# A graph network on one core: the small memsets between indirect DMAs on GpSimd are taken out of six stages

## Chip, core and metric

The kernel runs on one NeuronCore of a Trainium2 chip. The metric is the device time of one execution in microseconds (us), as the median of several executions. The engines are called as in the profile: PE is TensorE (matmuls; PEld is its weight load), DVE is VectorE, ACT is ScalarE, POOL is GpSimd, SP is SyncE, which here only issues DMAs. A semaphore is a counter that one engine or DMA raises and another waits for.

## What is computed

Four graph layers over 6250 nodes and 100000 edges, each added to the node features x. Cut to what matters:

```python
edge_index = stack([src, dst])
x = x + gin(relu(layernorm(x)), edge_index, ...)                        # two convolutions
x = x + attention(relu(layernorm(x)), edge_attr3_2x32, src, dst, ...)   # per-edge softmax, segment max and sums
x = x + tent_conv(relu(layernorm(x)), edge_attr_2, weight, edge_index)
x = x + spline_layers(relu(layernorm(x)), edge_index, edge_attr_3, ...) # table rows picked per edge, summed per node
```

Every layer picks a row per edge and sums over the edges of a node: `jax.ops.segment_sum(x[src], dst, num_segments=N)`.

## The kernel before

Edges are sorted first, once by source and once by destination, into slots. A slot belongs to one of 104 groups of 8 tiles of 128 edges (`G = 104`, `T = 8`); the sort works through 98 such groups (`NE // T`). After the sort every stage is a loop over groups. The stages run one after the other, with a barrier of all engines between them, in this order: the sort (`place_phase`, scatters rows by their source slot), the turn (`turn_phase`, reads those rows, computes on them and scatters them by destination slot), the first sum, the second sum (`second_sum_phase`, gathers node rows; beside it `PairTable` makes a large table on PE and ACT), the scores (`score_phase`), the messages (`message_phase`), the tent (`tent_phase`) and the last gather (`spline_phase`).

**GpSimd's part.** In each of these stages except the first sum, POOL issues the indirect DMAs and does nothing else: eight for a group, one per tile of 128 rows. Five stages do so through `gather` (L1757, the DMA is L1764), the sort at L699 and the turn at L948. Before a group, POOL waits until what it needs is there: in the second sum, the scores, the tent and the last gather `indices.ready`, which DVE raises when it has copied the indices of that group (L1739, L1744); in the turn `joined`, which ACT raises when it has filled in the rows (L934); in the sort `placed`, `headed` and `brought`. Within a group, before tile 0 and tile 4, `Landings.pace` makes it wait until the same half of the group before has landed. DVE copies the indices three groups ahead, so POOL can issue for at most that many groups more than DVE has begun.

**The memsets.** `Spare` (L133) holds a tile of 128 x 8 x 192 f32 that nothing reads. After every odd tile POOL clears one eighth of it (`clear`, L155) and raises `cleared`; before tile 0 and tile 4 `again` (L146) waits for the clears of one half group earlier. So a group has 8 DMAs and 4 memsets. The messages do the same gathers without `Spare`. The clears are thus in the sort, the turn, the second sum, the scores, the tent and the last gather: 4 in each of 98 + 5 x 104 = 618 groups.

**What the other engines do with a group.** PE, DVE and ACT hand the group on to one another by semaphores, and it is PE's that the prediction speaks of:

- sort: PE ranks a group (L632 to L639) and raises `ranked`; DVE waits for it before L603 and ends with `placed`.
- turn: PE transposes (L905, raises `turned`), ACT copies (L926), PE picks (L912, raises `picked`), ACT joins (L934, raises `joined`), and PE sums (L917, raises `summed`) for DVE (L886).
- tent: PE transposes (L1976), ACT copies (L1961), PE picks (L1982, raises `picked`), DVE waits for it before L1946 and later copies the next indices (L1744); PE sums (L1988).
- last gather: DVE copies indices (L1739), waits for `summed` of two groups before, makes the one-hot tile (L268), multiplies (L2027) and reduces (L2030); PE sums (L2106) and raises `summed`.

The loops of the last gather, word for word:

```python
indices.put(dve, g + 3, (b + 3) % 4)

dve.wait_ge(summed, g)
one_hot(dve, hot16[b2][:], column.of[:], k.lo_s[:, tiles(g)]).then_inc(hot, 1)
gathered.wait(dve, b, i + 1)
dve.wait_ge(weighed, g + 1)
corners.sum(dve, c, got[b], weight[b2], prod[b2], msg[b2]).then_inc(based, 1)
```

## Time and profile before

| | us |
|---|---|
| median of 3 runs | 11930.78 |
| lowest and highest of them | 11922.58 and 11940.91 |
| span of the profiled execution | 11956.6 |

| engine, of the span | busy us |
|---|---|
| PE | 5851.1 (49%) |
| DVE | 6365.8 (53%) |
| ACT | 3375.5 (28%) |
| POOL | 6265.8 (52%) |

The profile is of one execution; the page gives its span and no other time of it, and the span is 25.8 us above the median. Busy time is the sum of an engine's instructions; the time in which an engine waits for a semaphore is idle time. No engine is busy for much more than half of the span. A DMA that POOL issues counts as busy on POOL while it is being issued, not while its data moves. In a timeline, a line gives the start, the duration, the engine and line, and in brackets how long the engine was idle before and what ended that as far as the profile can infer it; "issue" stands for nothing that it shows.

### The profile page before, as it was taken

The page shows a single profiled execution, that of the slowest core. Times are in us where ns is not written, and L with a number is a line of the kernel's source. Part 1 is how long each engine was busy: PE and PEld are TensorE (multiplying, and loading weights), DVE is VectorE, ACT ScalarE, POOL GpSimd, SP SyncE. Part 2 cuts the span into 40 slices and gives each one's busy share as a digit, 9 for nine tenths or more (in the row PEclk, how much of TensorE's full clock was granted, in tenths as well). Part 3 has the DMA queues.
Part 4 walks back from the last instruction along what each step waited for, and adds up shares of the span by engine and source line. Part 5 has one row for each costly group of instructions (what it writes and reads, how often), then busy time and mean ns, then how long its engine had stood idle before and what let it go on. Part 6 is the DMA issues. An engine that isn't in the chain of part 4 may idle for free. (4 is left out here: it accounts for less than half of the span.)

```text
span 11956.6 us, 144077 instructions
## 1 busy us (share of the span) xinstructions
PE 5851.1 (49%) x32456; PEld 4649.4 (39%) x32585; DVE 6365.8 (53%) x16741; ACT 3375.5 (28%) x7561; POOL 6265.8 (52%) x8257
## 2 busy tenths in 40 slices
PE   4223244434566566566666466666433333742222
PEld 2111133333444344355555466666333333422222
DVE  6444555554311111366666788888455555654555
ACT  0000022222133333111111477777312111321111
POOL 3767566663155555255555344444055565046665
PEclk8555565655566666565656555555655555865555
DMA  6331222222555555122223699999111112876666
GB/s 192 111 110 57 60 56 58 58 57 66 169 190 190 183 190 175 34 67 67 67 66 66 262 350 349 350 350 351 73 38 38 38 38 37 296 256 199 194 199 180
DMA packets 894565, 1760.03 MB, mean 147 GB/s; under 512 B 486979, under 2 KB 487288, under 8 KB 889897
## 3 DMA queue, kind: packets, MB, share of 16 engines
q0 software_dynamic: 317952, 1023.05, 27.3%
q1 hardware_dynamic: 537384, 598.27, 15.0%
q10 hardware_dynamic: 39168, 138.04, 2.9%
q8 instruction: 23, 0.38, 0.0%
q14 instruction: 38, 0.30, 0.0%
HBM read 1150.36 MB, written 611.50 MB: 147 GB/s over the span
## 5 line engine op out<-in xcount | busy, mean ns | idle before, releaser
L1764 POOL DMA_INDIRECT got<-corners,now x1664 | 1599.6, 961 | 1835.4 <-issue 1064.2
L1764 POOL DMA_INDIRECT got<-node_rows,now x1664 | 1602.6, 963 | 1713.3 <-issue 1334.6
L1764 POOL DMA_INDIRECT got<-patches,now x832 | 795.8, 956 | 899.5 <-issue 603.1
L948 POOL DMA_INDIRECT d_rows<-row x832 | 836.0, 1005 | 533.7 <-issue 522.6
L1670 PE MATMUL made_p<-weights,turned 64*128 64x320 f32 x2450 | 795.4, 648 | 559.2 <-ACT z L1694 295.4
L2567 PE MATMUL sum_p<-msg_s,hot_s 128*128 128x64 f32 x3328 | 737.3, 423 | 595.4 <-DVE msg_s L2022 595.4
L699 POOL DMA_INDIRECT s_rows<-row_now,pos_i x784 | 756.6, 965 | 379.5 <-issue 372.0
L2567 PEld LDWEIGHTS sum_p<-msg_s,hot_s 128*128 128x128 f32 x3328 | 717.7, 332 | 604.3 <-DVE msg_s L2022 604.3
L2106 PE MATMUL acc_p<-msg,hot_s 128*128 128x32 f32 x1664 | 376.2, 402 | 1004.5 <-DVE msg L2030 785.1
L1812 DVE TENSOR_TENSOR a<-a,sum_p 128x64 f32 x832 | 183.5, 221 | 1244.0 <-remote 785.5
L1694 ACT COPY z<-made_p 128x384 f32<-128x384 f32 x1225 | 526.4, 489 | 973.0 <-DMA d_rows<-row 516.7
L1670 PEld LDWEIGHTS made_p<-weights,turned 64*128 64x128 f32 x2450 | 457.7, 262 | 830.5 <-ACT z L1694 407.8
L2106 PEld LDWEIGHTS acc_p<-msg,hot_s 128*128 128x128 f32 x1664 | 362.7, 330 | 1018.8 <-issue 1018.8
L155 POOL MEMSET spare<- 128x192 f32 x2472 | 694.1, 281 | 0.9
L268 DVE TENSOR_TENSOR hot<-column,lo_s 128x1024 bf16<-128x1024 bf16 x312 | 215.2, 690 | 673.9 <-DMA got<-node_rows,now 645.2
L2016 DVE TENSOR_TENSOR got<-got,weight 128x512 f32<-128x512 f32 x832 | 518.7, 684 | 58.3 <-PE sum_p L2567 19.5
L2092 ACT CAST hot_s<-hot 128x1024 f32<-128x1024 bf16 x104 | 212.4, 2042 | 1148.1 <-DVE hot L268 898.8
L886 DVE TENSOR_TENSOR sums<-sums,sum_p 128x126 f32 x832 | 237.9, 286 | 557.6 <-DMA d_rows<-empty 320.0
L2681 ACT ACTIVATE prod<-prod,below,alpha 128x32 f32<-128x32 f32 x1664 | 516.4, 398 | 0.0
L912 PE MATMUL feat_p<-h,turned_s 128*128 x832 | 122.1, 264 | 770.3 <-ACT turned_s L926 694.5
L632 PE MATMUL rank_p<-one,before 128*128 128x400 bf16 x98 | 48.8, 498 | 858.2 <-DVE one L417 697.2
L1961 ACT COPY turned_s<-turned_p 128x1024 bf16<-128x1024 bf16 x104 | 105.3, 1012 | 1265.1 <-remote 717.2
(424 smaller groups left out, 15148.1 us busy)
## 6 DMA issues: line engine op xcount, KB each, us to landing
corners<-z SPq DMA_DIRECT2D x245, 960.0 KB
corners<-z SPq DMA_DIRECT2D x98, 864.0 KB
d_rows<-empty ACTq DMA_DIRECT2D x32, 1586.0 KB
row<-d_rows SPq DMA_DIRECT2D x104, 488.0 KB
corners<-z SPq DMA_DIRECT2D x49, 672.0 KB
s_rows<-empty ACTq DMA_DIRECT2D x32, 962.0 KB
row<-s_rows SPq DMA_DIRECT2D x104, 296.0 KB
got<-node_rows,now POOLq DMA_INDIRECT x1664
```

The source lines that it names most:

```text
L155: pool.memset(self.of[:, t, :], 0.0).then_inc(self.cleared, 1)
L268: return dve.tensor_tensor(out, column16, mid(lo, LO), ALU.is_equal)
L699: pool.indirect_dma_start(out=s_rows, out_offset=bass.IndirectOffsetOnAxis(ap=pos_i[b][:, t, 0:1], axis=0), in_=row_now[b][:, t, :], in_of ...
L886: c.after(dve.tensor_tensor(to, to, part(1 - b2, t), ALU.add))
L948: pool.indirect_dma_start(out=d_rows, out_offset=bass.IndirectOffsetOnAxis(ap=to[:, t, DPOS:DPOS + 1], axis=0), in_=row[b][:, t, :], in_of ...
L1670: nc.tensor.matmul(self.made_p[s % self.BANKS][:, 0:self.col], self.turned[rows, :], self.weights[rows, q * self.col:(q + 1) * self.col], ...
L1694: self.k.nc.scalar.copy(to, of).then_inc(self.out, 1)
L1764: pool.indirect_dma_start(out=to[b][:, t, :], out_offset=None, in_=table, in_offset=bass.IndirectOffsetOnAxis(ap=indices.now[b][:, t:t + 1 ...
L2016: m = dve.tensor_tensor(v, v, last(weights[:, now, 2 * n:2 * n + 2], C), ALU.mult)
L2106: m = nc.tensor.matmul(at_block(acc, now[t]), hot_s[b2][:, t, :], msg[b2][:, t, :], start=False, stop=False)
L2567: m = nc.tensor.matmul(sum_p[b2][:, t, :], hot_s[b2][:, t, :], msg_s[b2][:, n, t, :], start=n == 0, stop=n == 1)
L2681: m = nc.scalar.activation(at[:, n, :], at[:, n, :], ACT.Exp, bias=below[b2][:, n:n + 1], scale=alpha[b2][:, n:n + 1])
```

## The change

It takes out the class `Spare` and every use of it: the memset after each odd tile, the two semaphores, and the wait before tile 0 and tile 4. The indirect DMAs, their order, and their `pace` waits stay as they are. Nothing else is changed; the messages are untouched.

```diff
-class Spare:
-    WIDTH = 192
-
-    def __init__(self, k, ph):
-        self.of = sb(k, ph, "spare", [LO, T, self.WIDTH])
-        self.cleared, self.seen = ph.sems("cleared", "spared")
-
-    def begin(self, pool):
-        pool.sem_inc(self.cleared, T // 2)
-
-    def again(self, pool, g, t):
-        if t % (T // 2) == 0:
-            pool.sem_inc(self.seen, 1)
-            pool.wait_ge(self.cleared, g * (T // 2) + (t + T // 2) // 2)
-            pool.sem_inc(self.seen, 1)
-
-    def clear(self, pool, t):
-        if t % 2 == 1:
-            pool.memset(self.of[:, t, :], 0.0).then_inc(self.cleared, 1)
...
-def gather(pool, to, table, indices, i, b, gathered, half=None, spare=None):
+def gather(pool, to, table, indices, i, b, gathered, half=None):
     for t in range(T):
...
         gathered.pace(pool, i, b, t)
-        if spare is not None:
-            spare.again(pool, i * len(to) + b, t)
         pool.indirect_dma_start(out=to[b][:, t, :], out_offset=None, in_=table,
...
-        if spare is not None:
-            spare.clear(pool, t)
...
-        spare = Spare(k, ph)
...
-                spare.begin(pool)
...
-                        gather(pool, got, table, indices, i, b, gathered, spare=spare)
+                        gather(pool, got, table, indices, i, b, gathered)
```

In the sort and in the turn the same three calls go from around their own indirect DMA. POOL's instructions of one group in the turn, before the change (a semaphore is printed here by the name under which its number was first used, so the names of the waits say little):

```order
L948 DMA d_rows<-row 106496x122 [waits scattered3a_1137]
L948 DMA d_rows<-row 106496x122
L155 MEMSET spare 128x192
L948 DMA d_rows<-row 106496x122 x2
L155 MEMSET spare 128x192
L150 REGISTER_ALU
L948 DMA d_rows<-row 106496x122 [waits cleared_1141,scattered3b_1138]
L948 DMA d_rows<-row 106496x122
L155 MEMSET spare 128x192
L948 DMA d_rows<-row 106496x122 x2
L155 MEMSET spare 128x192
```

The same group with the change, where the DMA's line is 916:

```order
L916 DMA d_rows<-row 106496x122 [waits scattered3a_1101]
L916 DMA d_rows<-row 106496x122 x3
L916 DMA d_rows<-row 106496x122 [waits scattered3b_1102]
L916 DMA d_rows<-row 106496x122 x3
```

Four memsets and the wait on `cleared` are gone, and nothing has changed places. The last gather, POOL, one group before:

```order
L150 ISA [waits cleared_472,brought0_464]
L1764 DMA got<-corners,now 128x640 [waits scattered2b_1136]
L1764 DMA got<-corners,now 128x640
L155 MEMSET spare 128x192
L1764 DMA got<-corners,now 128x640 x2
L155 MEMSET spare 128x192
L150 REGISTER_ALU [waits brought1_465]
L1764 DMA got<-corners,now 128x640 [waits scattered2b_1136]
L1764 DMA got<-corners,now 128x640
L155 MEMSET spare 128x192
L1764 DMA got<-corners,now 128x640 x2
L155 MEMSET spare 128x192
```

and with the change:

```order
L1729 DMA got<-corners,now 128x640 [waits scattered1b_1098,brought0_464]
L1729 DMA got<-corners,now 128x640 x3
L1729 DMA got<-corners,now 128x640 [waits brought1_465]
L1729 DMA got<-corners,now 128x640 x3
```

Here too only the memsets and their wait are gone; what POOL waits for at tiles 0 and 4 is the landing of the half before and, at tile 0, the indices.

## Rows read from the trace of the kernel before

**Rows 1.** The page, busy times: us (share of the span) xinstructions

```profile
PE 5851.1 (49%) x32456; PEld 4649.4 (39%) x32585; DVE 6365.8 (53%) x16741; ACT 3375.5 (28%) x7561; POOL 6265.8 (52%) x8257
```

**Rows 2.** The page, groups by cost: the memsets: busy us, mean ns | idle before

```profile
L155 POOL MEMSET spare<- 128x192 f32 x2472 | 694.1, 281 | 0.9
```

**Rows 3.** Windows of second sum, messages: length; PE, PEld, DVE, ACT, POOL busy; clock; DMA

```profile
3236.00:4791.00 1555.00, 956.38 (x4934) 619.13 (x4934) 271.78 (x1046) 531.09 (x1250) 906.13 (x1247) 0.67 0.53 184
...
6667.00:8363.00 1696.00, 1088.48 (x5693) 1074.84 (x5693) 1394.93 (x3570) 1222.99 (x3652) 808.94 (x832) 0.50 0.92 352
```

**Rows 4.** Timeline of POOL in the last gather: start us, us, what [idle before]

```profile
11594.16 0.95 POOL L1764 DMA_INDIRECT got<-corners,now  x1 [11.87 <-issue]
11595.42 0.95 POOL L1764 DMA_INDIRECT got<-corners,now  x1 [0.30 <-issue]
11596.36 0.28 POOL L155 MEMSET spare<- 128x192 f32 x1
11596.80 0.95 POOL L1764 DMA_INDIRECT got<-corners,now  x1 [0.16 <-issue]
...
11636.00 0.28 POOL L155 MEMSET spare<- 128x192 f32 x1
11647.85 0.95 POOL L1764 DMA_INDIRECT got<-corners,now  x1 [11.57 <-issue]
```

**Rows 5.** Timeline of the messages, POOL: a gather right after another

```profile
7321.83 0.94 POOL L1764 DMA_INDIRECT got<-corners,now  x1 [0.30 <-issue]
```

**Rows 6.** Timelines of PE and DVE in the last gather, same stretch as rows 4

```profile
11606.45 3.61 PE L2106 MATMUL acc_p<-msg,hot_s 128*128 128x32 f32 x16 [3.07 <-issue]
...
11613.86 0.16 DVE L1739 COPY now<-spline_i 128x8 int32 x1
11639.91 0.69 DVE L268 TENSOR_TENSOR hot<-column,lo_s 128x1024 bf16<-128x1024 bf16 x1 [25.90 <-DMA got<-node_rows,now]
...
11646.53 0.16 DVE L1739 COPY now<-spline_i 128x8 int32 x1
```

**Rows 7.** Timeline of the sort: PE, POOL, DVE

```profile
702.24 1.82 PE L639 MATMUL rank_p<-one,ones 128*128 128x500 bf16 x7
...
719.34 0.27 POOL L155 MEMSET spare<- 128x192 f32 x1
720.53 1.00 DVE L603 TENSOR_TENSOR rank_p<-rank_p,run 128x800 f32<-128x800 f32 x1 [19.91 <-issue]
```

**Rows 8.** Timelines of PE, ACT and POOL in the turn

```profile
1698.11 1.15 PE L912 MATMUL feat_p<-h,turned_s 128*128 x8 [1.19 <-ACT turned_s L926]
...
1703.77 0.72 PE L905 MATMUL turned_p<-ident,hot 128*128 128x128 bf16 x8
...
1701.69 0.80 ACT L934 CAST row<-feat_p 128x768 bf16<-128x768 f32 x1 [1.56 <-remote]
1717.77 1.01 ACT L926 COPY turned_s<-turned_p 128x1024 bf16<-128x1024 bf16 x1 [15.28 <-DMA blocks<-found_i]
...
1694.39 0.98 POOL L948 DMA_INDIRECT d_rows<-row  x1 [7.31 <-issue]
...
1715.70 0.31 POOL L155 MEMSET spare<- 128x192 f32 x1
1722.91 0.98 POOL L948 DMA_INDIRECT d_rows<-row  x1 [6.90 <-issue]
```

**Rows 9.** Timelines of PE, DVE and POOL in the tent

```profile
9517.72 1.09 PE L1982 MATMUL here_p<-t,turned_s 128*128 x8 [1.19 <-issue]
...
9503.74 0.18 DVE L1946 TENSOR_TENSOR uvw<-head_s,there 128x24 f32<-128x24 f32 x1 [0.93 <-PE here_p L1982]
...
9525.06 0.18 DVE L1946 TENSOR_TENSOR uvw<-head_s,there 128x24 f32<-128x24 f32 x1 [7.22 <-DMA weights<-slim_w]
...
9522.70 0.27 POOL L155 MEMSET spare<- 128x192 f32 x1
9531.26 0.95 POOL L1764 DMA_INDIRECT got<-patches,now  x1 [8.29 <-issue]
```

More of the change, by code:

```diff
@@ L696, in _ @@
                         for t in range(T):
-                            spare.again(pool, i * 2 + b, t)
                             scattered.pace(pool, i, b, t)
@@ L836, in part @@
             return sum_p[b][:, t // 4, (t % 4) * (K3 + 1):(t % 4 + 1) * (K3 + 1)]
-        spare = Spare(k, ph)
         with nc.Block() as block:
@@ L937, in _ @@
             def _(pool):
-                spare.begin(pool)
                 with pool.Fori(0, QUADS) as i:
@@ L945, in _ @@
                         for t in range(T):
-                            spare.again(pool, i * 4 + b, t)
                             scattered.pace(pool, i, b, t)
@@ L951, in _ @@
                                 oob_is_err=False).then_inc(scattered.landing(b, t), 16)
-                            spare.clear(pool, t)
                 for b in range(4):
@@ L1761, in gather @@
         gathered.pace(pool, i, b, t)
-        if spare is not None:
-            spare.again(pool, i * len(to) + b, t)
         pool.indirect_dma_start(out=to[b][:, t, :], out_offset=None, in_=table,
                                 in_offset=bass.IndirectOffsetOnAxis(ap=indices.now[b][:, t:t + 1], axis=0)).then_inc(gathered.landing(b, t), 16)
-        if spare is not None:
-            spare.clear(pool, t)
 def second_sum_phase(k, table, dest, making):
@@ L1782, in second_sum_phase @@
         other = PairTable(k, ph, *making)
-        spare = Spare(k, ph)
         with nc.Block() as block:
@@ L1786, in _ @@
             def _(pool):
-                spare.begin(pool)
                 with pool.Fori(0, QUADS) as i:
@@ L1901, in cells @@
             tent.cells(dve, c, head[:, :, UV:UVW], head[:, :, NODE], tent_i[:])
-        spare = Spare(k, ph)
         with nc.Block() as block:
@@ L1906, in _ @@
             def _(pool):
-                spare.begin(pool)
                 with pool.Fori(0, QUADS) as i:
@@ L1912, in _ @@
                         pool.sem_inc(seen, 1)
-                        gather(pool, got, table, indices, i, b, gathered, spare=spare)
+                        gather(pool, got, table, indices, i, b, gathered)
             @block.vector
@@ L2051, in spline_phase @@
         corners = Corners(C)
-        spare = Spare(k, ph)
         with nc.Block() as block:
@@ L2055, in _ @@
             def _(pool):
-                spare.begin(pool)
                 with pool.Fori(0, QUADS) as i:
@@ L2061, in _ @@
                         pool.sem_inc(seen, 1)
-                        gather(pool, got, conv.table, indices, i, b, gathered, spare=spare)
+                        gather(pool, got, conv.table, indices, i, b, gathered)
             @block.vector
@@ L2176, in per_head @@
             return x[:].rearrange("p t (h f) -> p t h f", h=HEADS)
-        spare = Spare(k, ph)
         with nc.Block() as block:
@@ L2191, in _ @@
                 nc.gpsimd.iota(row_i[:], pattern=[[1, 1]], base=0, channel_multiplier=1).then_inc(prepared, 1)
-                spare.begin(pool)
                 with pool.Fori(0, QUADS) as i:
@@ L2197, in _ @@
                         pool.sem_inc(seen, 1)
-                        gather(pool, got, table, indices, i, b, gathered, spare=spare)
+                        gather(pool, got, table, indices, i, b, gathered)
             @block.vector
```

## The prediction

> **What bounds the kernel now.** I read the busy times, the groups by cost, the windows of the stages, and then timelines of POOL, PE, DVE and ACT side by side in four stages.
>
> The busy times show no engine over 53% of the span [rows 1], so an average names no bound. The windows show what else two of the stages do: the second sum has PE busy for 956 of 1555 us and ACT for 531, with the table it makes; the messages have DVE busy for 1395 of 1696 us [rows 3]. In the other stages POOL is the busiest engine, and its timeline has a pattern: it issues without a pause for some groups, then stands idle. In the last gather such a run is four groups, 11594.16 to 11636.28, and then 11.57 us of idle [rows 4]; in the turn it is two groups, 1694.39 to 1716.01, and 6.90 us [rows 8]; in the tent two groups and 8.29 us [rows 9].
>
> What ends these runs is seen on the other engines. In the last gather the sixteen matmuls that DVE needs for its L268 (the sum of two groups before) end at 11610.06, and DVE's last instruction at 11614.02. DVE then starts L268 at 11639.91, after 25.90 us of idle, which is 3.6 us after POOL stopped [rows 4, 6]. (The profile names a gather as what ended it, but one of a table that this stage doesn't read; in the code the only wait ahead of L268 is the one for `summed`.) DVE's index copy at 11646.53 then lets POOL go on at 11647.85. In the sort PE ends the ranking at 704.06, and DVE's L603 starts at 720.53, 0.9 us after POOL stopped [rows 7]. In the turn the transpose ends at 1704.49, ACT's copy of it starts at 1717.77, 1.8 us after POOL stopped [rows 8]. In the tent the pick ends at 9518.81, and DVE's L1946 starts at 9525.06, 2.1 us after POOL stopped [rows 9]. So a signal that PE gives while POOL issues one indirect DMA after another can arrive 6 to 30 us late, and it arrives 1 to 4 us after POOL stops. Not every one is late: in the tent the signal of the first group of a run has L1946 starting at 9503.74, after only 0.93 us of idle [rows 9], and in the turn the pick that ends at 1699.26 releases ACT's L934 at 1701.69, 2.4 us late, within POOL's run [rows 8]. Those are what lets a run be two groups long.
>
> A second reading of these rows weakens this. The Trainium skill (Perfetto Trace Analysis, summary of the profiler window per engine type) says that a TensorE instruction's end is estimated, and that the propagation of its semaphore isn't in the profile. By that rule the matmuls themselves might end late, the runs would have nothing to do with it, and the sum would be that of the first rival. Against this speaks that in all four places the waiting engine starts within 4 us of POOL's stop.
>
> **The change, part by part.**
>
> *The clears themselves.* There are 2472, and their 694.1 us of busy time [rows 2] is not what they cost. A DMA that follows a DMA starts 1.26 us after it; one that has a clear in between starts 1.38 us after it, since the clear fills a time in which the profile otherwise has POOL idle (0.30 us before a DMA, none before the clear, 0.16 us behind it) [rows 4]. The same 0.30 us stands between gathers that never had clears [rows 5]. So a clear costs 0.12 us, a group 0.48 us (10.56 down to 10.08), and all 618 groups 297 us. All of that lies inside POOL's runs.
>
> *The wait on `cleared`.* The clears it waits for lie half a group back and have ended; POOL shows no idle time for it. Nothing.
>
> *What the clears do beside that.* They take POOL off the indirect DMAs for 0.4 us in every 2.6 us. Does that help PE's signals through? No row shows it directly, so this term is bounded from both sides. At the one end nothing changes in the length of the runs. At the other end the signals that arrive within a run today come only when it ends. The prices of that:
>
> - Turn. Two groups take 28.5 us today (1694.39 to 1722.91) [rows 8]. If the pick's signal waits for POOL's stop, POOL pauses after the first group for 1.8 us (the lag after a stop), 0.8 us (ACT's L934) and about 1.2 us to the next DMA (as from the index copy's end, 11646.69, to 11647.85) [rows 4, 6, 8]: some 4 us per pair of groups.
> - Tent. A pair takes 2 x 10.6 + 8.3 = 29.5 us [rows 9]. If the first group's signal is late too, the groups run singly: 2 x (10.1 + 8.3) = 36.8 us, 7.3 us more.
> - Sort and last gather. Four groups and a pause are 4 x 10.56 + 11.6 = 53.8 us, 13.5 per group. With runs of three, 3 x 10.1 + 11.6 = 41.9, or 14.0 per group: 0.5 us more in each of 202 groups. With runs of four as now, 0.5 us less.
> - Second sum and scores: no price of their own; PE's other work paces part of the groups [rows 3], so I count half of the gain.
>
> I take the middle, half of the runs cut, since the rows are near neither end: signals within a run arrive, but some late. Turn: 26 of 52 pairs x 4 = +104, minus 50 for the clears, +54. Tent: 26 x 7.3 = +190, minus 25 for the pairs that stay, +165. Sort and last gather: 0. Second sum and scores: 2 x 104 x 0.48 / 2 = -50. First sum, messages, tables, dense stages: untouched, 0. Sum: +169 us on the profiled 11956.6, whose span is 25.8 us above the median; against the median **12100 us**.
>
> The ends: every run cut gives +158 in the turn, +380 in the tent, +101 in sort and last gather, and nothing gained elsewhere, +639, or 12570. None cut and every clear paid back gives -297, or 11634.
>
> **The rivals.**
>
> *POOL's pace decides (faster).* The runs keep their lengths and every pause its own: each pause begins when POOL stops, so a shorter run moves all behind it forward. This is the straight reading of rows 4 to 9, and nothing in the trace contradicts it. With all of it 11634; with half of it in the second sum and the scores 11684. It decides as soon as fewer than about one run in four is cut: at a quarter, the turn gives +52 - 50, the tent +95 - 37, the sort and the last gather -49, and second sum and scores -50, in sum -39. Chance 0.30.
>
> *Both cancel (same).* Some quarter to a third of the runs is cut, or the pauses grow by what the runs lose: a signal is late by a time of its own, and DVE's work between two runs is the same. Within 24 us of 11931. Chance 0.10.
>
> *The gathers' landing sets the pace.* Without clears POOL may reach `pace` before the half before has landed. In the messages, where groups have no clears and DMA engines are busy for 0.92 of the time, POOL's gathers still follow at 0.30 us [rows 3, 5], so I give this no chance of its own; it would make the gain zero in the last gather, 50 us.
>
> *The change doesn't do what it says.* It removes the memsets and their waits and nothing else, as the instruction lists show; no chance.
>
> **How the numbers follow.** Forecast 0.60, first rival 0.30, second 0.10. A measurement of this kernel can tell about 0.2%, 24 us, from no change. The forecast's own range is 11960 to 12450; the full 12570 asks for every run to be cut and I leave it out. Down to 11680 it takes in the first rival but for its last 50 us. So 11680 to 12450, with 0.60 slower, 0.10 same, 0.30 faster.
>
> **What the next profile would show.** If right: no L155, gathers 1.26 us apart everywhere, the tent's runs of two groups partly broken into single groups and the turn's with a pause of about 4 us in them, with more idle time on POOL in both than before, and the second sum and the scores slightly shorter. If the first rival is right, each of the six stages is shorter by up to 50 us (the sort 47) and the pauses are 11.6, 6.9 and 8.3 us as now. The forecast is wrong if the tent and the turn aren't longer than now.

## The result, and the profile after

The changed kernel takes 12056.95 us, the median of 4 runs (12047.11 to 12068.57), beside 11926.68 us of the kernel before, the median of 4 runs (11890.57 to 11940.91). The ratio is 1.0124, with a 95% interval of 1.0105 to 1.0142: slower, by 1.2%. The profiled execution took 12062.57 us, with a span of 12060.8 us, 104 us longer than that of before.

The page of the changed kernel, busy times and the gathers' groups (busy us, mean ns | idle before):

```profile
PE 5806.3 (48%) x32456; PEld 4635.9 (38%) x32585; DVE 6326.9 (52%) x16741; ACT 3368.2 (28%) x7561; POOL 5609.8 (47%) x5785
...
L1729 POOL DMA_INDIRECT got<-patches,now x832 | 804.5, 967 | 984.6 <-DVE now L1711 742.7 <-issue 235.7 <-DMA got<-patches,now 6.2
```

POOL is busy for 656 us less than in [rows 1], nearly all of it the memsets of [rows 2], and the kernel is longer all the same. So POOL stands idle for some 760 us more. The clock isn't it: the mean granted clock of PE is 0.578 before and 0.579 after.

Windows of the seven stages with indirect DMAs, each from its first to its last one (columns as in rows 3), changed kernel: sort, turn, second sum, scores, messages, tent, last gather:

```profile
166.00:1410.00 1244.00, 347.02 (x1248) 157.90 (x1248) 576.63 (x1458) 35.40 (x192) 753.82 (x784) 0.58 0.28 89
1459.00:2913.00 1454.00, 579.69 (x3308) 514.66 (x3307) 772.54 (x2590) 398.14 (x515) 839.66 (x832) 0.59 0.20 55
3284.00:4861.00 1577.00, 913.90 (x4916) 604.42 (x4917) 269.19 (x1036) 524.98 (x1250) 794.14 (x832) 0.67 0.52 181
5022.00:6685.00 1663.00, 1014.66 (x6828) 820.24 (x6926) 955.04 (x2324) 297.55 (x630) 811.66 (x832) 0.60 0.25 64
6796.00:8493.00 1697.00, 1089.12 (x5696) 1075.56 (x5696) 1396.75 (x3574) 1224.04 (x3653) 815.43 (x832) 0.50 0.92 352
8778.00:10282.00 1504.00, 581.97 (x3217) 516.30 (x3217) 839.54 (x3226) 294.43 (x202) 804.46 (x832) 0.50 0.17 38
10663.00:12024.00 1361.00, 371.31 (x1643) 356.75 (x1644) 688.64 (x726) 222.16 (x207) 788.87 (x832) 0.50 0.65 199
```

From the first to the last indirect DMA, worked out from the traces in the same way, the stages took before: 1217.9, 1434.5, 1554.5, 1615.3, 1695.7, 1522.4 and 1367.4 us. After: 1244.2, 1453.5, 1576.7, 1662.9, 1696.4, 1503.1 and 1360.7. The sort lost 26 us, the turn 19, the second sum 22, the scores 48; the messages, which never had clears, stand still; the tent gained 19 and the last gather 7. That is +90 of the +104. Each of these is one execution of either kernel; the first two experiments below give every stage a second one.

Timelines of the last gather, changed kernel, one run of POOL of four groups: POOL, then PE, then DVE:

```profile
11171.76 0.95 POOL L1729 DMA_INDIRECT got<-corners,now  x1 [13.14 <-DVE now L1706]
11173.02 0.95 POOL L1729 DMA_INDIRECT got<-corners,now  x1 [0.30 <-issue]
...
11210.64 0.95 POOL L1729 DMA_INDIRECT got<-corners,now  x1 [0.30 <-issue]
11224.67 0.95 POOL L1729 DMA_INDIRECT got<-corners,now  x1 [13.07 <-DVE now L1706]
...
11192.26 3.62 PE L2063 MATMUL acc_p<-msg,hot_s 128*128 128x32 f32 x16 [4.34 <-issue]
...
11216.98 0.69 DVE L243 TENSOR_TENSOR hot<-column,lo_s 128x1024 bf16<-128x1024 bf16 x1 [24.78 <-DMA got<-node_rows,now]
...
11223.60 0.16 DVE L1706 COPY now<-spline_i 128x8 int32 x1
```

This is the view in which the result can be read. Before, POOL's run began at 11594.16 and DVE's `hot` started at 11639.91, 45.75 us later [rows 4, 6]. Now they are 11171.76 and 11216.98, 45.22 us. POOL, however, stopped 42.1 us after its run's start before, and 39.8 us now: it stops 2.3 us sooner and the signal that DVE waits for comes 0.5 us sooner. Most of the rest went into the pause, 13.07 us where it was 11.57. (A run is here and below what POOL issues without a pause of over 2.5 us.)

The turn shows the same: POOL's run starts at 1639.98 and ACT's copy at 1663.19, 23.21 us later; before, 23.38 us (1694.39 and 1717.77) [rows 8]. From one run's start to the next it is 28.04 us after and 28.52 before.

```profile
1639.98 0.98 POOL L916 DMA_INDIRECT d_rows<-row  x1 [7.53 <-issue]
...
1668.02 1.12 POOL L916 DMA_INDIRECT d_rows<-row  x1 [7.32 <-ACT row L904]
...
1663.19 1.01 ACT L896 COPY turned_s<-turned_p 128x1024 bf16<-128x1024 bf16 x1 [16.52 <-DMA blocks<-found_i]
```

And the tent, POOL and DVE:

```profile
9067.08 0.95 POOL L1729 DMA_INDIRECT got<-patches,now  x1 [8.91 <-DVE now L1711]
9096.03 0.95 POOL L1729 DMA_INDIRECT got<-patches,now  x1 [8.91 <-DVE now L1711]
...
9090.18 0.18 DVE L1905 TENSOR_TENSOR uvw<-head_s,there 128x24 f32<-128x24 f32 x1 [11.38 <-PE here_p L1941]
9099.37 0.18 DVE L1905 TENSOR_TENSOR uvw<-head_s,there 128x24 f32<-128x24 f32 x1 [0.91 <-PE here_p L1941]
```

The release comes 23.10 us after the run's start (9067.08 to 9090.18), for 16 DMAs as in the turn. The runs are still two groups long (49 of 51 are), and within a run the first group's signal still gets through, after 0.91 us as before [rows 9]. The forecast's largest term, the tent's runs cut into single groups, is not there.

The sort is different. Its lines, first one of the kernel before (the start of the run that ends in [rows 7]), then three of the changed kernel:

```profile
677.05 0.96 POOL L699 DMA_INDIRECT s_rows<-row_now,pos_i  x1 [6.45 <-issue]
```

```profile
571.88 0.96 POOL L671 DMA_INDIRECT s_rows<-row_now,pos_i  x1 [9.32 <-issue]
...
617.12 1.00 DVE L577 TENSOR_TENSOR rank_p<-rank_p,run 128x800 f32<-128x800 f32 x1 [17.42 <-remote]
...
623.04 0.96 POOL L671 DMA_INDIRECT s_rows<-row_now,pos_i  x1 [10.94 <-issue]
```

Before, the release stood 43.5 us after the run's start (677.05 to 720.53); now it is 45.2, though POOL stops some 2 us sooner. Over all runs of four groups the medians are 43.0 us (12 runs) and 45.1 (20 runs). So in the sort the signal itself comes later without the clears.

Is it the data that comes later? The DMA view of the same 54 us of the last gather, in 40 slices of 1.35 us, before (from 11594) and after (from 11171.6):

```profile
DMA  0687878878787786987888788788978860000000
GB/s 0 125 201 258 266 224 262 250 239 269 216 250 258 269 231 197 338 239 186 296 235 235 273 258 243 243 231 254 277 205 266 243 224 8 0 0 0 0 0 0
```

```profile
DMA  0587878887987887798878878888888200000000
GB/s 0 155 201 220 326 220 288 262 258 254 269 258 254 254 284 250 239 292 258 285 239 258 281 239 254 258 262 254 266 266 273 91 0 0 0 0 0 0 0 0
```

The transfers end in slice 34 before and in slice 32 after, some 44.7 and 42.5 us from the run's start by the last packet. They keep step with POOL, 2.2 us sooner, and PE's signal does not. So in this stage neither POOL's stop nor the landing of the data sets the time at which PE's signal gets through.

### The profile page after: what moved, and what is told of

It reads as the page before. It is cut to its first block and busy times, and to the rows that moved or that the text cites. A ratio compares the mean times of both kernels' runs of the same rounds, so it can differ in the third digit from the quotient of the medians.

```text
span 12060.8 us, 137891 instructions
## 1 busy us (share of the span) xinstructions
PE 5806.3 (48%) x32456; PEld 4635.9 (38%) x32585; DVE 6326.9 (52%) x16741; ACT 3368.2 (28%) x7561; POOL 5609.8 (47%) x5785
## 5 line engine op out<-in xcount | busy, mean ns | idle before, releaser
L1637 PE MATMUL made_p<-weights,turned 64*128 64x320 f32 x2450 | 753.7, 632 | 625.3 <-ACT z L1661 329.9
L887 PE MATMUL sum_p<-basis,hot_s 128*128 128x126 f32 x1664 | 382.3, 423 | 79.2 <-ACT hot_s L898 66.1
```

The lines of the kernel that those rows point to most:

```text
L887: m = nc.tensor.matmul(part(b2, t), hot_s[b2][:, t, :], basis[b2][:, t, :], start=True, stop=True)
L1637: nc.tensor.matmul(self.made_p[s % self.BANKS][:, 0:self.col], self.turned[rows, :], self.weights[rows, q * self.col:(q + 1) * self.col], ...
```

## The experiments

Each time is compared with the kernel before on the same chip. There the kernel before took 11925 to 11940 us (medians), but for the chip of e10 and e11, where it took 11737; so the ratios are what to compare.

| kernel | DMAs apart in the last gather, us | ratio | 95% interval |
|---|---|---|---|
| changed kernel, no clears | 1.25 | 1.0124 | 1.0105 to 1.0142 |
| e3, clears of 8 elements | 1.26 | 1.0286 | 1.0273 to 1.0300 |
| e4, no memset, semaphore kept | 1.25 | 1.0192 | 1.0177 to 1.0207 |
| before, clears of 192 | 1.32 | 1 | |
| e5_w384 | 1.40 | 0.9557 | 0.9529 to 0.9585 |
| e8_w480 | 1.44 | 0.9293 | 0.9274 to 0.9312 |
| e7, four of 576 at the group's end | 1.50 | 0.9362 | 0.9343 to 0.9382 |
| e5_w576 | 1.48 | 0.9123 | 0.9101 to 0.9145 |
| e9, iota of 576 | 1.50 | 0.9140 | 0.9120 to 0.9161 |
| e11_w768 | 1.56 | 0.9455 | 0.9436 to 0.9474 |
| e10, a width for each stage | 1.43 (by stage, 1.43 to 1.53) | 0.9013 | 0.8998 to 0.9029 |
| e12, each width lower | 1.42 (by stage, 1.42 to 1.52) | 0.9043 | 0.9026 to 0.9061 |

The distance is a mean over neighbouring indirect DMAs, from start to start, without the pauses over 0.7 us. In the last gather two of them with a clear between take 2 x 0.95 of DMA, 0.30 and 0.16 idle and the clear itself, so 2.36 us plus the clear, halved; without a clear, or with one under 0.2 us, it is 1.25 to 1.26. For e7 it is an average over a group. Other stages are wider apart at the same clear: with 576 it is 1.52 us in the turn, whose DMAs take 1.0 us each, and 1.50 in the tent.

**Which stages want their clears.** e1 leaves them out in the tent and the last gather alone, e2 in the four others alone. The edit, for e1 (the same lines in the phase of the tent and in that of the last gather, where `gather` takes `conv.table`; for e2 in the other four, in the sort and the turn around their own DMA):

```
-        spare = Spare(k, ph)
-                spare.begin(pool)
-                        gather(pool, got, table, indices, i, b, gathered, spare=spare)
+                        gather(pool, got, table, indices, i, b, gathered)
```

> The clears are left out in the tent and the last gather alone; the sort, the turn, the second sum and the scores keep theirs. By stage the changed kernel was 19 us shorter in the tent and 7 us in the last gather. If the stages are independent (theory of this study: in each stage the clears trade 0.12 us each against later signals of PE, and each stage has its own balance), this kernel is 26 us faster than before, ratio 0.998, with the other five stages within 5 us of before. If the loss of the change is not in the stages that show it (a state carried over from one to the next, or a slower or faster run as a whole), the tent and the last gather come out otherwise, by over 10 us, and the ratio is within 0.1% of 1 or above.

Measured: 0.9996, 95% 0.9984 to 1.0008 (11937.31 us median, beside 11934.03). The tent came out 23 us shorter and the last gather 6, as expected, but stages that weren't touched moved by -24 us (turn), -16 (scores), -10 (sort) and +11 (second sum) in this one profiled execution. That execution was the fastest of its 12, 36 us under their median. So a stage's length varies by some 10 to 25 us between executions, and one pair of traces can't settle 19 or 7 us. Over the whole kernel the interval leaves room for a gain of at most 19 us where 26 were expected: leaving the clears out in the tent and the last gather alone gives little or nothing.

> The complement: clears stay in the tent and the last gather, and are gone in the sort, the turn, the second sum and the scores. If the stages are independent: +26, +19, +22 and +48 us in these four, the tent and the last gather as before, and in all some 115 to 145 us slower than before, ratio 1.010 to 1.012. If the clears of the tent and the last gather are what matters for the whole, it is nearer to before than 60 us.

Measured: 1.0121, 95% 1.0103 to 1.0140. The whole loss of the change lies in the sort, the turn, the second sum and the scores: +32, +27, +38 and +40 us there (the tent, which kept its clears, stood 18 us above its length of before, the last gather 10 below). With e1 and e2 every stage has two executions with clears of 192 and two without. The sort (1218 and 1208 us with, 1244 and 1250 without), the turn (1435 and 1411, 1454 and 1461), the second sum (1555 and 1566, 1577 and 1593) and the scores (1615 and 1600, 1663 and 1656) are longer without in both; the tent is shorter without in both (1522 and 1541, 1503 and 1499); the last gather can't be told (1367 and 1357, 1361 and 1362).

**What in a clear helps.** e3 makes the clears short; e4 takes the memset away and lets the sequencer raise the semaphore.

```
-    WIDTH = 192
+    WIDTH = 8
```

```
-            pool.memset(self.of[:, t, :], 0.0).then_inc(self.cleared, 1)
+            pool.sem_inc(self.cleared, 1)
```

> All clears stay, but each writes 8 elements per partition instead of 192, so it should take under 150 ns in place of 281. Theory of this study (late signals of PE): an instruction of POOL's own between two indirect DMAs is what lets a held signal through, its length matters little: pauses as before (7.3 us sort, 6.7 turn, 8.3 tent, 11.5 last gather, medians), time within 30 us of before, possibly up to 100 us faster. Rival 1 (the clear works as a delay: what counts is how much time lies between DMAs): the time comes out between before and the changed kernel, about 60 us over before or more, and the pauses lie between. Rival 2 (landing or queue backlog of the gathers sets the release): as rival 1, since DMAs are issued sooner.

Measured: 1.0286, 95% 1.0273 to 1.0300, the slowest of all. The page of e3 for the clears:

```profile
L155 POOL MEMSET spare<- 128x8 f32 x2472 | 316.3, 128 | 1.1 <-issue 0.2
```

A run's start on POOL in its last gather, and DVE's release in that run:

```profile
11182.54 0.95 POOL L1764 DMA_INDIRECT got<-corners,now  x1 [13.33 <-issue]
...
11227.98 0.69 DVE L268 TENSOR_TENSOR hot<-column,lo_s 128x1024 bf16<-128x1024 bf16 x1 [19.11 <-DMA got<-node_rows,now]
```

A clear of 128 ns fits into the 0.30 us of idle that stands before a DMA anyway, so e3 issues its DMAs as fast as the changed kernel. All 2472 clears are there, between the same DMAs, and they help nothing. This kills the theory with which I went in, that an instruction of POOL's own lets a held signal through. Beside the kernel before, only the length of the clears is another, so the 2.9% are the price of the closer DMAs. The pause of 13.33 us is that of the changed kernel, and the release comes 45.44 us after the run's start (11182.54 to 11227.98).

But e3 is 1.6% slower than the changed kernel, at the same distance between DMAs, and half of that lies in the tent: 1621.5 us, 1503.1 in the changed kernel. The tent's runs are of two groups in both, and the release comes later:

```profile
9187.19 0.95 POOL L1764 DMA_INDIRECT got<-patches,now  x1 [13.51 <-issue]
...
9212.44 0.18 DVE L1946 TENSOR_TENSOR uvw<-head_s,there 128x24 f32<-128x24 f32 x1 [13.76 <-PE here_p L1982]
```

That is 25.25 us after the run's start, which is also the median, where it is 23.1 in the changed kernel and 23.2 in the kernel before.

> The memsets are gone, but POOL's sequencer still raises the semaphore cleared after every second tile and waits on it twice a group. If the executed memset is what helps, this is like the changed kernel: 1.010 to 1.014 of before, pauses of 10.4 us in the sort and 13.2 us in the last gather. If the semaphore traffic on POOL's sequencer is what helps (third rival), it is like before or faster, pauses of 7.3 and 11.5 us, ratio up to 0.98, since the 0.12 us of each clear are saved as well.

Measured: 1.0192, 95% 1.0177 to 1.0207. Slower too, so over the whole kernel the semaphore isn't what helps. By stage it is not neutral, though. Its windows of the sort and the tent:

```profile
167.00:1316.00 1149.00, 345.71 (x1246) 157.14 (x1243) 579.77 (x1456) 35.37 (x192) 752.02 (x784) 0.59 0.29 96
8693.00:10323.00 1630.00, 581.93 (x3216) 516.19 (x3216) 831.14 (x3223) 294.08 (x202) 791.35 (x832) 0.50 0.17 35
```

Beside the changed kernel, with DMAs as close, the sort is 95 us shorter, shorter also than in the kernel before, in runs mostly of three groups with short pauses; the tent is 127 us longer, with the release 25.2 us after the run's start as in e3. The last gather:

```profile
10949.67 0.94 POOL L1764 DMA_INDIRECT got<-corners,now  x1 [11.94 <-issue]
...
10995.01 0.69 DVE L268 TENSOR_TENSOR hot<-column,lo_s 128x1024 bf16<-128x1024 bf16 x1 [18.54 <-DMA got<-node_rows,now]
```

Again 45.34 us from start to release (this run has a pause of 2.03 us in it, which is why POOL's stop lies later). In four kernels, with POOL's stop at 42.1, 39.8, 40.3 and 41.4 us, the release stands at 45.75, 45.22, 45.44 and 45.34. A run of this stage is 32 DMAs; in the turn, with 16 DMAs, it is 23.2 to 23.4 us. Both are about 1.41 to 1.46 us per DMA issued, whether POOL needs 1.26 or 1.32 for it. The sort with clears (43.0 us for 32 DMAs) and the tent of e3 and e4 (25.2 for 16) don't fit that number. The others gave a new theory: something takes about 1.43 us for each indirect DMA, POOL issues faster than that, and most of PE's signals get through only when what has piled up is worked off. If so, DMAs issued more slowly than 1.43 us should take the whole wait away.

**Wider clears.** e5_w384 and e5_w576 (and e8, e11 with 480 and 768) have, beside the width, half as many tiles, since only every second was used:

```
-    WIDTH = 192
+    WIDTH = 576
-        self.of = sb(k, ph, "spare", [LO, T, self.WIDTH])
+        self.of = sb(k, ph, "spare", [LO, T // 2, self.WIDTH])
-            pool.memset(self.of[:, t, :], 0.0).then_inc(self.cleared, 1)
+            pool.memset(self.of[:, t // 2, :], 0.0).then_inc(self.cleared, 1)
```

> All clears kept, each twice as wide (384), estimated at 442 ns from the 128 ns of width 8 and the 281 ns of width 192, so DMAs lie 1.40 us apart on average instead of 1.32. New theory, formed on the runs so far: in the last gather the sums' signal released DVE 45.6 us after a run's start before the change, 45.3 after it, 45.5 with narrow clears and 45.4 without memsets, though POOL stopped at 42.1, 39.8, 40.0 and 41.4; in the turn 23.3, 23.2, 23.3 and 23.3. So the release is not set by POOL's stop: some path takes about 1.42 us for each indirect DMA (45.6 / 32, 23.2 / 16), POOL issues them faster, and PE's signals get through when the backlog is worked off. By that theory the pauses shrink by what POOL is later (last gather 11.5 to about 9), the time is no longer than before and, since more signals get through within runs, up to 150 us shorter. Rival (PE's signals wait for POOL's stop, or a clear costs its own time): 0.08 x 8 x 618 = 400 us slower, or half of it.

Measured: 0.9557, 95% 0.9529 to 0.9585, 517 us less where 150 at most was expected. Runs in the last gather are now mostly of seven or eight groups. One of eight, 64 DMAs:

```profile
10606.73 0.95 POOL L1764 DMA_INDIRECT got<-corners,now  x1 [10.01 <-issue]
...
10706.42 0.95 POOL L1764 DMA_INDIRECT got<-corners,now  x1 [10.21 <-issue]
...
10698.42 0.69 DVE L268 TENSOR_TENSOR hot<-column,lo_s 128x1024 bf16<-128x1024 bf16 x1 [15.11 <-DMA got<-node_rows,now]
```

The release is 91.69 us after the start, 1.43 us for each of 64 DMAs. It is the fourth in this run: DVE was held and let go 31.8, 46.1 and 69.7 us after the start as well, so signals also get through inside a long run. With that said, the last release fits the number in runs of 16, 32 and 64.

> Clears three times as wide (576), estimated at 600 ns, DMAs 1.48 us apart on average: slower than the 1.42 us per DMA at which the backlog is worked off by the new theory. By that theory no backlog forms, PE's signals come promptly and POOL runs on for many groups: a group takes about 11.9 us, and the turn, the tent and the last gather come down to 1240 to 1300 us each (1434, 1522, 1367 before); in all 300 to 700 us faster than before. Rival (POOL's stop releases the signals): pauses as before, each group 1.3 us longer, 618 groups, up to 800 us slower.

Measured: 0.9123, 95% 0.9101 to 0.9145, 1037 us less than before, where 300 to 700 were expected. The sum was too small; the unbroken runs came out as written. Page of e5_w576, busy times; then its windows of the turn, the tent and the last gather:

```profile
PE 5863.4 (54%) x32456; PEld 4642.0 (43%) x32585; DVE 6623.1 (61%) x16741; ACT 3382.8 (31%) x7561; POOL 7056.1 (65%) x8257
```

```profile
1389.00:2656.00 1267.00, 612.11 (x3308) 524.18 (x3306) 842.62 (x2589) 398.17 (x515) 1071.60 (x1248) 0.57 0.24 63
...
8029.00:9277.00 1248.00, 597.05 (x3296) 530.10 (x3296) 959.65 (x3295) 301.60 (x206) 1052.53 (x1248) 0.50 0.22 46
...
9636.00:10868.00 1232.00, 371.85 (x1645) 357.17 (x1645) 698.12 (x731) 219.35 (x207) 1036.25 (x1248) 0.50 0.77 220
```

POOL works for 790 us more than before [rows 1] and the kernel is 8.8% shorter: each of these three stages is a single run of 104 groups without one pause over 0.7 us. The wait that held DVE in the last gather, by lines over the whole stage, before, in the changed kernel and in e5_w576:

```profile
L268 DVE TENSOR_TENSOR hot<-column,lo_s 128x1024 bf16<-128x1024 bf16 x103 | 70.6, 685 | 657.9 <-DMA got<-node_rows,now 645.2 <-issue 8.7 <-PE acc_p L2106 4.1
```

```profile
L243 DVE TENSOR_TENSOR hot<-column,lo_s 128x1024 bf16<-128x1024 bf16 x103 | 70.8, 687 | 654.3 <-DMA got<-node_rows,now 606.8 <-PE acc_p L2063 27.0 <-issue 20.6
```

```profile
L268 DVE TENSOR_TENSOR hot<-column,lo_s 128x1024 bf16<-128x1024 bf16 x104 | 70.5, 678 | 0.0
```

657.9, 654.3 and 0.0 us of idle time before the same instruction. The matmuls that it waits for are the same in all three.

**Time, or the clear itself; spread, or in one lump.** e9 puts an iota of 576 in place of each clear (and makes the tile int32); e7 puts the four clears behind the eighth DMA of a group, and waits for those of the group before ahead of that DMA alone.

```
-            pool.memset(self.of[:, t, :], 0.0).then_inc(self.cleared, 1)
+            pool.iota(self.of[:, t // 2, :], pattern=[[1, self.WIDTH]], base=0, channel_multiplier=0).then_inc(self.cleared, 1)
```

```
-        if t % (T // 2) == 0:
+        if t == T - 1:
...
-            pool.wait_ge(self.cleared, g * (T // 2) + (t + T // 2) // 2)
+            pool.wait_ge(self.cleared, (g + 1) * (T // 2))
...
-        if t % 2 == 1:
-            pool.memset(self.of[:, t, :], 0.0).then_inc(self.cleared, 1)
+        if t == T - 1:
+            for n in range(T // 2):
+                pool.memset(self.of[:, n, :], 0.0).then_inc(self.cleared, 1)
```

> In the place of each clear of 576 an iota over 576 elements, estimated at the same 600 ns (128 elements took 225 ns, 1 took 124 in the profile of before). Theory (only the time between DMAs matters): 0.912, within 0.005 if the iota takes as long as the clear. If it is the clear's writes of zeros, or the kind of instruction, that lets the signals through: otherwise.

Measured: 0.9140, 95% 0.9120 to 0.9161, with 629 ns for each iota in place of 600:

```profile
L155 POOL IOTA spare<- 128x576 int32 x2472 | 1556.0, 629 | 19.5
```

Between these two kinds of instruction there is no difference; the time is what they share.

> The same four clears of 576 per group as in the fastest run so far, but all behind the group's eighth DMA instead of one behind every second: eight DMAs 1.26 us apart, then about 2.5 us without a DMA. If what counts is the average over a group (a backlog worked off at about 1.42 us per DMA, 0.16 x 8 = 1.3 us of it at a group's end, gone in the pause), it is as fast as with clears of 576 in between, ratio 0.91 to 0.93. If a pause of some length between neighbouring DMAs is what lets PE's signals through, one place per group is still such a pause, and the signals come late by up to a group: 0.93 to 0.97. If POOL's spread over time is of no matter and only the pitch of neighbours is, it is as slow as narrow clears plus the time of the wide ones, over 1.03.

Measured: 0.9362, 95% 0.9343 to 0.9382. The clears are the same four of 600 ns, and 0.024 of the gain is lost: by its number it is the second case, but by the stages it is a mixture of the first two. The sort, the turn and the last gather run unbroken or nearly so; the scores have 71 pauses, half of them of at most 0.98 us, and are no longer for it (1353 us, 1366 in e5_w576); the tent is back in runs of four groups (1356 us where e5_w576 took 1248) and the second sum in runs of one and two (1472 us, 1400). So the average sets most of it, and a signal that meets eight DMAs in close order can still come too late for a stage with little slack.

> Width 480, estimated at 520 ns, DMAs 1.44 us apart on average, at the 1.42 to 1.44 us that the releases gave per DMA. Theory of the backlog: here the step to runs of 104 groups happens, the turn and the last gather without pauses or nearly so; 0.905 to 0.93. If the gain grows with the width alone, in a line between 384 (0.956) and 576 (0.912), it is 0.934, with pauses left in every stage.

Measured: 0.9293, 95% 0.9274 to 0.9312, just inside what the backlog asked for (0.93) and better than the line between 384 and 576 (0.934). It is no single step over the whole kernel: the last gather is one run of 104 groups at 1.44 us but for one pause of 0.9 us (1199 us), the turn nearly so (8 short pauses); the tent still breaks (1301 us), and so do the second sum and the scores (1455 and 1486 us).

> Width 768, estimated at 770 ns: DMAs 1.56 us apart, past the point from which no backlog forms. Theory: in the sort, the turn, the tent and the last gather only POOL's own pace counts, a group takes 12.5 us and 104 of them 1300, so these four stages are 40 to 80 us longer each than with 576, the second sum and the scores are 20 to 80 us shorter each, in all 11000 us within 80, ratio 0.915 to 0.93. If more room between the DMAs goes on helping in every stage, it is below 0.91.

Measured: 11091.83 us, 12 above the expected range; the ratio to the 11736.76 us of before on this faster chip is 0.9455, 95% 0.9436 to 0.9474, and misses the expected 0.915 to 0.93. The direction is as expected: each clear takes 761 ns, and POOL's own pace is the bound but in the tent, which has 20 pauses of some 1.3 us. Against 576, on another chip, the sort is 62 us longer, the turn 83, the tent 89 and the last gather 66; the second sum is 91 shorter and the scores 26. The best distance lies between 1.43 and 1.53 us, by stage.

**A width for each stage.** `Spare` takes a width; e10 gives 464 to the sort and the last gather, 480 to the turn, 576 to the tent, 672 to the second sum and the scores. e12 gives 432, 448, 528 and 624.

```
-    def __init__(self, k, ph):
-        self.of = sb(k, ph, "spare", [LO, T, self.WIDTH])
+    def __init__(self, k, ph, width):
+        self.of = sb(k, ph, "spare", [LO, T // 2, width])
...
-        spare = Spare(k, ph)
+        spare = Spare(k, ph, 464)
```

> A width for each stage, from the stages of the runs with 480 and 576: 464 in the sort and the last gather, 480 in the turn, 576 in the tent, 672 in the second sum and the scores. From the stage lengths measured so far (sort 1146, turn 1263, last gather 1199 at 480, tent 1248 at 576, second sum 1362 and scores 1313 with the iota of 629 ns, against 1400 and 1366 with the clear of 610) the backlog theory gives 10903 - 29 - 3 - 33 - 38 - 54, or about 10745 us, ratio 0.901, with each stage within 20 us of its own number. If stages hand their state on, single stages differ from their own number by over 30 us.

Measured: 10577.55 us, beside 11736.76 of the kernel before on the same chip; ratio 0.9013, 95% 0.8998 to 0.9029, the fastest kernel of this study. Its windows, sort to last gather:

```profile
165.00:1308.00 1143.00, 358.99 (x1248) 162.23 (x1248) 633.48 (x1458) 35.36 (x192) 954.90 (x1176) 0.58 0.29 97
1356.00:2600.00 1244.00, 607.71 (x3308) 520.73 (x3307) 847.76 (x2589) 398.13 (x515) 1047.97 (x1248) 0.57 0.24 64
2970.00:4243.00 1273.00, 852.46 (x4947) 582.28 (x4947) 282.74 (x1065) 521.27 (x1250) 1076.71 (x1248) 0.71 0.65 224
4397.00:5667.00 1270.00, 964.36 (x7078) 800.58 (x7077) 1017.64 (x2375) 303.86 (x645) 1074.12 (x1248) 0.68 0.35 85
5756.00:7453.00 1697.00, 1088.73 (x5694) 1075.19 (x5693) 1396.42 (x3573) 1223.59 (x3653) 808.47 (x832) 0.50 0.92 352
7739.00:8987.00 1248.00, 597.03 (x3296) 530.10 (x3296) 968.49 (x3295) 301.70 (x206) 1052.31 (x1248) 0.50 0.22 46
9346.00:10540.00 1194.00, 372.41 (x1648) 357.74 (x1648) 697.97 (x728) 219.61 (x208) 997.56 (x1248) 0.50 0.79 227
```

POOL issues without a pause over 0.7 us in the turn, the second sum, the scores and the tent, and nearly so in the sort and the last gather. The sort, the turn, the tent and the last gather lie within 21 us of what was expected; the second sum and the scores came out 91 and 44 us shorter than that, beyond the 30 us that were named as the sign of stages handing their state on; with 672 their last pauses go too, which explains it without that (they took 1362 and 1313 us with the iota, with 38 and 29 pauses). The total is 167 us under the 10745 expected, and the ratio is the one expected. This chip ran the kernel before in 11737 us where the others took some 11930, so part of that may be the chip's: its granted clock was a little higher as well, 0.590 where e5_w576 had 0.579.

> Every width of the version by stage one step lower: 432 in the sort and the last gather, 448 in the turn, 528 in the tent, 624 in the second sum and the scores, DMAs 1.42, 1.43, 1.46 and 1.50 us apart. Theory of the backlog (1.43 us per DMA): in the tent, the second sum and the scores a group takes 0.32 us less, 33 us per stage, as long as the runs stay unbroken; the sort, the turn and the last gather stand at the edge and pauses may come back there, 10 to 40 us each instead of 20 us gained. In all 10480 to 10620 us at the speed of the chip on which the version by stage took 10578, ratio 0.893 to 0.905. If the edge lies higher (pauses back in the tent or the scores as well), above 0.91.

Measured: 0.9043, 95% 0.9026 to 0.9061 (10781.35 us beside 11925.03). Not faster than e10. By the distances measured, the tent at 1.49 us is unbroken but for 6 short stops (1250 us); the turn, at 1.49 as well, has 15 pauses (1287 us), the last gather at 1.42 runs of 11 to 15 groups (1217 us), and at 1.51 and 1.52 us pauses come back in the second sum and the scores (30 and 28 of them, 1349 and 1315 us). The sort alone gained, 10 us.

## Why the prediction was right, and where not

The sign and nearly the size came out: 12100 us forecast, 12057 measured. The terms behind them didn't, and the size is luck. By the sign that the prediction gave for itself ("wrong if the tent and the turn aren't longer than now") it failed in the tent.

- **The clears' own cost**, 0.12 us each, 297 us in all: right. DMAs follow each other at 1.25 to 1.26 us in the changed kernel, and a run of four groups is 39.8 us where it was 42.1, 2.3 us for the 1.9 of the sum.
- **The wait on `cleared` costs nothing**: the profile of before puts 15.9 us of POOL's idle time down to the clears, which is small but not nothing. What it costs beside that, the runs show only at the changed kernel's pace: e3 and e4 keep the wait and the raising of the semaphore, and are 1.6% and 0.7% slower than that kernel. So the 1.2% of the change can be read as two parts, by e3: closer DMAs cost 2.9%, and with the short clears, their semaphore and the wait gone 1.6% come back. Why a few semaphore instructions on POOL move the tent by +118 us in e3 and +127 in e4, and the sort by -95 in e4, was not settled.
- **"It arrives 1 to 4 us after POOL stops"** is the step that failed. The rows were read rightly and the wrong end was taken for the cause. In the last gather, the turn and the tent the signal comes at a time that counts from the run's start, about 1.43 us for each DMA issued in it, and it lies just behind POOL's stop only because POOL needs some 1.32 us for the same. In the sort it isn't tied to POOL's stop either, and comes 2 us later without the clears. That is why the first rival ("each pause begins when POOL stops, so a shorter run moves all behind it forward") fell as well: the pauses grew, in the median from 7.3 to 10.4 us in the sort, 6.7 to 7.3 in the turn, 8.3 to 8.9 in the tent, 11.5 to 13.2 in the last gather. "The pauses grow by what the runs lose: a signal is late by a time of its own" stood in the second rival, with a chance of 0.10; it is what happened in the last gather and the tent, with a loss in other stages on top. (The pause of 11.6 us that the sum took for the sort was the last gather's; the sort's own median was 7.3.)
- **Half of the turn's and the tent's runs cut into single groups**, +54 and +165 us: neither. The runs of two stayed (50 of 52 in the turn, 49 of 51 in the tent), and the two stages came out at +19 and -19 us. The middle between two bounds was a guess.
- **What cost the time** is a milder form of the same: signals that used to come early come late. In the turn 13 of 45 two-group runs were followed by the next within 27.0 us of their start, now 2 of 50; the others take about 28.4 us before and 28.0 now. In the sort four groups take 51.0 us from start to start where they took 49.1 (medians). Runs of five groups became rare there, 2 of 27 where it was 9 of 23, but they cost 12.7 us a group before, more than the 12.3 of the runs of four, so their loss is not the price. In the scores one group takes 17.9 us where it took 16.6; in the second sum 29 runs of one group became 42, and two groups take 31.9 us for 29.4. "Second sum and scores shorter by 50" was wrong in sign, they are 70 us longer. The total fits by luck, because terms too high by 184 us in the tent and 35 in the turn stand against terms too low by 120 us in the second sum and the scores and by 26 in the sort.
- **The Trainium skill's rule** against my reading (the Trainium skill, Perfetto Trace Analysis, summary of the profiler window per engine type: a TensorE end is estimated, and semaphore propagation isn't in the profile) would have had the matmuls themselves end late, with nothing to do with POOL. The runs decide against that use of it: with other instructions on POOL alone the idle time before DVE's `hot` goes from 657.9 us to 0.0. No run tells a late end of the matmuls from a late signal; both would depend on POOL here, and "the signal gets through" stands in this text for either.
- **The landing** was rightly given no chance: the transfers end 2.2 us sooner in the changed kernel's runs. The Trainium skill (Perfetto Trace Analysis, DMA Instruction — SWDGE (GPSIMD)) says that the profile's end of such an instruction on GpSimd is that of the making of descriptors, not of the transfer; the trace agrees: in the last gather the last packet of a run ends some 2.8 us behind the end of POOL's last DMA.

Shown: more time between the indirect DMAs on POOL takes the waits away, and less of it costs time; a clear as such doesn't help, and a memset and an iota do the same. Not shown: that this distance alone decides. At one distance, the semaphore instructions of e3 and e4 move single stages by up to 127 us, either way. Argued only: that it is a backlog. The time per DMA over runs of 16, 32 and 64 and the end of the pauses at 1.43 to 1.44 us in the last gather fit it; the sort before the change (43.0 us for 32 DMAs) and the early signals inside runs don't fit it as it stands. What piles up, why mainly PE's signals are held by it, and why the turn, the tent, the second sum and the scores want 1.49 to 1.53 us and not 1.43, stays open.

## What to carry to other kernels

When an engine waits for a signal that was long due, measure its arrival from the start of the burst on the other engines as well as from its end: the one that stays the same when the burst is made faster or slower points at the cause. Do so in several stages: here three agreed and a fourth did not. A DMA-issuing engine that stands idle between bursts may be too fast and not too slow; before taking its filler work away, double it once and see. In this kernel DMAs 1.43 to 1.53 us apart, stage by stage, were worth 10% of the time; going from 1.32 to 1.26 cost 1.9 to 2.9% with the semaphore kept (e4, e3) and 1.2% without it.

## What the runs showed of the hardware

- PE's signals are held up while GpSimd issues indirect DMAs of 128 rows in close order, and the last of them gets through at about 1.43 us for each DMA of the burst: 23.1 to 23.4 us for 16 in the turn and the tent, 45.2 to 45.8 for 32 in the last gather, 91.7 for 64. Exceptions are the sort with clears of 192 (43.0 for 32) and the tent of e3 and e4 (25.2 for 16). The size of the rows doesn't show in it: the turn's DMAs move 0.99 MB in 16, the last gather's 10.49 MB in 32. At 1.48 us apart (e5_w576) the last gather shows no such wait at all.
- POOL's memset costs 128 ns for 8 elements per partition, 281 for 192, 441 for 384, 521 for 480, 601 for 576 and 761 for 768. Between two indirect DMAs one of 128 ns adds nothing to their distance: 1.26 us in e3, 1.25 to 1.26 without it.
- Filler work of 0.29 us per DMA (1443.1 us of clears over 4944 DMAs in e10) on the engine that issues them made this kernel 10% faster, with the other engines' instructions unchanged.
